# Contexts turned by VectorE instead of TensorE, a third value piece before the first scores, a shorter list of matmuls in the tail

### What does this kernel compute?

```python
q = (layernorm(x) @ Wq + bq)                      # 2 x 128 x 512
kv = (ctx @ Wkv + bkv)                            # 2 x 2048 x (512 keys, 512 values), 16 heads of 32
scores = einsum('bhqd,bhkd->bhqk', q, k) / sqrt(32)
attn = softmax(scores, axis=2)                    # over the queries
x = x + einsum('bhqk,bhkd->bhqd', attn, v) @ Wo + bo
x = x + self_attention(layernorm(x))              # 4 local heads, 12 global heads
x = x + mx_quantised_linear(layernorm(x))
```

### What was edited?

- The context load of units 1 to 7 comes in four parts of 32 partitions, in packets of 128 elements, so that each 32x32 block has its channels in its columns. VectorE turns each chunk of 128x512 in place in 32x32 blocks (`turn`), ScalarE copies the high part (`split_turned`), VectorE subtracts it (`turned_low`). Unit 0 is still transposed by TensorE. Chunk k now holds the channels 4p + k, and Wkv is loaded in the same order.
- Unit 1 is turned in slots 0 to 3, unit u + 2 in slots 9, 11, 13 and 15 of unit u; each low part follows one slot later. The first value piece of a unit waits for the low part of its last chunk.
- The transposes of unit 1 leave the prologue, and V 2 of unit 0 moves from slot 0 to the prologue.
- In the tail the filler matmuls (`keep_clock`) of the last slot and of the last mix are gone, two of the four pieces of batch 0's self projection move from the slots 123 to 126 behind the last output projection in place of five fillers, the causal mask and the bias of batch 1 are added by matmuls, two copies go from VectorE to ScalarE, and the last steps of the self attention are reordered.

```diff
-PROLOGUE = ([("T", c, 0) ...] + [("K", m, 0) ...] + [("T", c, 1) for c in range(C)]
-            + [("V", t, 0) for t in range(2)])
+TURN = {c: (c, 1) for c in range(C)}
+TURN.update({slot_of(u, 2 + c // 2, 1 + 2 * (c % 2)): (c, u + 2) for u in range(UNITS - 2) for c in range(C)})
+PROLOGUE = ([("T", c, 0) for c in range(C)] + [("K", m, 0) for m in range(C)]
+            + [("V", t, 0) for t in range(3)])
-SELF = range(123, 127)
+SELF = (123, 125)
-KEEP_CLOCK = range(127, ALL_SLOTS)
...
+        ctx_blocks = ctx_in.rearrange("b (n d j) (i r) -> n b i d j r", n=UNITS_PER_B, d=D, i=HG)
+        blocks_raw = raw[:].rearrange("p t (q r) -> p (t q) r", r=P)
+        natural_raw = raw[:].rearrange("p t (m k) -> p t k m", k=C)
+        chunk_raw = raw[:].rearrange("p t (q a k) -> p k (t q) a", k=C, a=D)
...
-                sp.wait_ge(piece, NUM["T", C - 1, u - 1] + 1)
-                sp.dma_start(raw[:], context(u)).then_inc(ctx_loaded, 16)
+                if u == 1:
+                    sp.wait_ge(piece, NUM["T", C - 1, 0] + 1)
+                else:
+                    sp.wait_ge(turned_lo, turned_at(C - 1, u - 1))
+                for i in range(HG):
+                    sp.dma_start(blocks_raw[head_rows(i)], ctx_blocks[u % UNITS_PER_B, u // UNITS_PER_B, i]
+                                 ).then_inc(ctx_loaded, 16)
...
+            def split_turned(c, u):
+                act.wait_ge(turned, turned_at(c, u))
+                if u >= 2:
+                    act.wait_ge(piece, NUM["K", C - 1, u - 2] + 1)
+                nc.scalar.activation(ctxT_hi[:, u % 2, c].rearrange("p (j d) -> p j d", d=D), chunk_raw[:, c], ACT.Copy
+                                     ).then_inc(turned_hi, 1)
...
+                    if kind == "V" and index == 0:
+                        pe.wait_ge(turned_lo, turned_at(C - 1, u))
...
+            def turn(c, u):
+                if c == 0:
+                    dve.wait_ge(ctx_loaded, 16 * HG * u)
+                nc.vector.transpose(chunk_raw[:, c], chunk_raw[:, c]).then_inc(turned, 1)
+
+            def turned_low(c, u):
+                dve.wait_ge(turned_hi, turned_at(c, u))
+                low, high = (a[:, u % 2, c].rearrange("p (j d) -> p j d", d=D) for a in (ctxT_lo, ctxT_hi))
+                nc.vector.tensor_tensor(low, chunk_raw[:, c], high.bitcast(F32), ALU.subtract).then_inc(turned_lo, 1)
...
+                if g - 1 in TURN:
+                    turned_low(*TURN[g - 1])
                 if t == 0 and q:
                     dve.wait_ge(exped, UT * q)
                     nc.vector.reciprocal(rsums[:, (q - 1) % 2], sums[:, (q - 1) % 2]).then_inc(summed, 1)
+                if g in TURN:
+                    turn(*TURN[g])
...
             cross(1, range(C - 2, C - 1))
-            keep_clock(2, proj[1], xt_filler)
             for t in range(UT):
                 pe.wait_ge(last_scaled, t + 1)
                 ins = mix_tile(last, t)
-                if t < UT - 1:
-                    keep_clock(1, proj[1], xt_filler)
             ins.then_inc(mixed, 1)
             keep_clock(1, proj[1], xt_filler)
             cross(1, range(C - 1, C))
-            keep_clock(5, proj[1], xt_filler)
+            self_proj(0, range(C // 2, C))
...
+            dots_mask()
             dots(1)
```

More of the change, by code:

```diff
@@ L51, in plan_pieces @@
         if u == 0:
-            plan[slot_of(0, 0, 0)] = ("V", 2, 0)
             plan[slot_of(0, 0, 2)] = ("V", 3, 0)
@@ L65, in plan_pieces @@
             plan[slot_of(u, 3, 2)] = ("V", 3, u + 1)
-        if u + 2 < UNITS:
-            for c in range(C):
-                plan.setdefault(slot_of(u, 2 + c // 2, 3), []).append(("T", c, u + 2))
     for r, g in enumerate((19, 35, 51, 67)):
@@ L73, in plan_pieces @@
         plan[g] = ("Y", t, UNITS - 1)
-    return {g: pieces if isinstance(pieces, list) else [pieces] for g, pieces in plan.items()}
+    return plan
 PLAN = plan_pieces()
-PROLOGUE = ([("T", c, 0) for c in range(C)] + [("K", m, 0) for m in range(C)] + [("T", c, 1) for c in range(C)]
-            + [("V", t, 0) for t in range(2)])
-ORDER = PROLOGUE + [p for g in sorted(PLAN) for p in PLAN[g]]
+TURN = {c: (c, 1) for c in range(C)}
+TURN.update({slot_of(u, 2 + c // 2, 1 + 2 * (c % 2)): (c, u + 2) for u in range(UNITS - 2) for c in range(C)})
+PROLOGUE = ([("T", c, 0) for c in range(C)] + [("K", m, 0) for m in range(C)]
+            + [("V", t, 0) for t in range(3)])
+ORDER = PROLOGUE + [PLAN[g] for g in sorted(PLAN)]
 NUM = {piece: n for n, piece in enumerate(ORDER)}
@@ L242, in perceiver_block @@
         bank_of = {("T", c, 0): (proj[0], proj[1], score[2], score[3])[c] for c in range(C)}
-        bank_of.update({("T", c, 1): (score[2], score[3], proj[0], proj[1])[c] for c in range(C)})
+        bank_of.update({("K", m, 0): (proj[0], proj[1], score[2], score[3])[m] for m in range(C)})
         for n, piece_key in enumerate(p for p in ORDER if p not in bank_of):
@@ L288, in perceiver_block @@
         piece, hi, drained = sem("piece"), sem("hi"), sem("drained")
+        turned, turned_hi, turned_lo = sem("turned"), sem("turned_hi"), sem("turned_lo")
         scored, maxed, exped = sem("scored"), sem("maxed"), sem("exped")
@@ L300, in context, with turned_at, weight_in_fours @@
             return ctx_rows[u % UNITS_PER_B, u // UNITS_PER_B]
+        ctx_blocks = ctx_in.rearrange("b (n d j) (i r) -> n b i d j r", n=UNITS_PER_B, d=D, i=HG)
+        blocks_raw = raw[:].rearrange("p t (q r) -> p (t q) r", r=P)
+        natural_raw = raw[:].rearrange("p t (m k) -> p t k m", k=C)
+        chunk_raw = raw[:].rearrange("p t (q a k) -> p k (t q) a", k=C, a=D)
+        def turned_at(c, u):
+            return C * (u - 1) + c + 1
+        def weight_in_fours(w):
+            return w.rearrange("(p k) n -> p k n", k=C)
         def weight(w):
@@ L333, in _, with load_wkv @@
         def _(sp):
[L335 to L339, removed]
-            def reload_raw(u):
-                sp.wait_ge(piece, NUM["T", C - 1, u - 1] + 1)
-                sp.dma_start(raw[:], context(u)).then_inc(ctx_loaded, 16)
+            def reload_raw(u):
+                if u == 1:
[5 more added lines that the diff above has]
+                                 ).then_inc(ctx_loaded, 16)
+            def load_wkv(n, cols):
+                sp.dma_start(wkv_raw[:, :, cols], weight_in_fours(xWkv)[:, :, cols]).then_inc(wkv_loaded[n], 16)
             def move_keys(m, u):
@@ L366, in move_queries @@
                                  ).then_inc(q_moved[b], 16)
+            sp.dma_start(raw[:], context(0)).then_inc(first_loaded, 16)
+            load_wkv(0, slice(0, 2 * P))
+            sp.dma_start(xt[:], x.rearrange("b p e -> p b e")).then_inc(x_loaded, 16)
+            load_wkv(1, slice(2 * P, E))
+            sp.dma_start(wq, weight(xWq)).then_inc(wq_loaded, 16)
             reload_raw(1)
-            sp.dma_start(wkv_raw[:, :, E:], weight(xWkv)[:, :, E:]).then_inc(wkv_loaded[2], 16)
+            load_wkv(2, slice(E, 2 * E))
             move_keys(0, 0)
@@ L378, in _ @@
             move_queries(0, q_hi_places[4:], q_hi[:, 0])
-            reload_raw(2)
             sp.wait_ge(cols_ready, 2)
@@ L384, in _ @@
             for g in range(ALL_SLOTS):
[L385 to L388, removed]
+                if g in PLAN and PLAN[g][0] == "K":
+                    move_keys(*PLAN[g][1:])
+                if g in TURN:
+                    c, u = TURN[g]
+                    if c == C - 1 and u + 1 < UNITS:
                         reload_raw(u + 1)
-                    if kind == "T" and index == C - 1 and u + 1 == UNITS:
-                        sp.wait_ge(piece, NUM[kind, index, u] + 1)
+                    if c == C - 1 and u + 1 == UNITS:
+                        sp.wait_ge(turned_lo, turned_at(c, u))
                         sp.dma_start(wo_sb[1], weight(xWo)).then_inc(w_loaded["o", 1], 16)
@@ L550, in _ @@
                                      ).then_inc(xT_out, 1)
-            for c in range(C):
-                split_T(c, 1)
             for n in range(C, 2 * C):
@@ L611, in dots_exp @@
                 for j in range(LH):
-                    ins = nc.scalar.activation(dots_sb[b][:, j], dots_sb[b][:, j], ACT.Exp,
+                    src = dots_bank[b][:, j * P:(j + 1) * P] if b else dots_sb[b][:, j]
+                    ins = nc.scalar.activation(dots_sb[b][:, j], src, ACT.Exp,
                                                bias=small[:, 4, j:j + 1], accum_out=small[:, 5, j:j + 1])
@@ L652, in _ @@
             for g in range(ALL_SLOTS):
-                pieces = PLAN.get(g, ())
-                if len(pieces) == 2:
-                    split_T(*pieces[0][1:])
                 exps(g)
[L658 to L662, removed]
+                if g in PLAN and PLAN[g][0] == "K":
+                    split_K(*PLAN[g][1:])
+                if g in TURN:
+                    split_turned(*TURN[g])
                 if g == NORM_T_OUT:
@@ L685, in _ @@
             norm_T_out(1)
```

(83 more changed lines are left out.)

### What does the profiler show before the change?

The page is one execution under the profiler, slowest core; times in us unless marked ns, Lnnn a source line. Parts: engine busy times, 40 slices in busy tenths (PEclk is TensorE's granted clock), DMA queues, the critical chain, the costliest instruction groups (busy, mean ns, idle before and its releaser), DMA issues.

```text
span 363.5 us, 7690 instructions
## 1 busy us (share of the span) xinstructions
PE 353.2 (97%) x2731; PEld 282.1 (78%) x2731; DVE 237.8 (65%) x439; ACT 251.8 (69%) x1160; POOL 51.6 (14%) x60
## 2 busy tenths in 40 slices
PE   7999999999999999999999999998999999999896
PEld 7778788888888888888886888687888888655555
DVE  2886577776876687678652854374655665439994
ACT  3466488878887788788875787486898898913400
POOL 7003011112012111111111120011111111100000
PEclk9999999999999999999999999999999999999999
DMA  7994703364446435553636654383534444900001
GB/s 285 379 198 112 273 0 86 96 201 115 108 99 207 103 95 180 159 159 92 202 91 196 202 151 142 88 286 73 165 89 105 100 110 118 344 12 2 1 0 58
DMA packets 27926, 49.79 MB, mean 137 GB/s; under 512 B 4712, under 2 KB 8048, under 8 KB 26864
## 3 DMA queue, kind: packets, MB, share of 16 engines
q1 hardware_dynamic: 27872, 49.30, 46.9%
q10 hardware_dynamic: 16, 0.00, 0.0%
HBM read 23.60 MB, written 0.52 MB: 66 GB/s over the span
## 4 chain that ended last, share of the span: by engine, by line
PE 85%; DVE 8%; ACT 4%; issue 1%; DMA 1%; SPq 1%; POOL 0%; POOLq 0%; DVEq 0%; ACTq 0%
PE score L798 13%; PE att L805 8%; PE proj L727 7%; PE proj L729 7%; PE proj L728 7%; PE proj L717 7%; PE proj L718 7%; PE proj L719 7%; PE proj L708 4%; ACT ex L648 2%; PE score L772 2%; PE score L742 2%; DVE kS L1135 1%; PE proj L742 1%; PE att L742 1%
## 5 line engine op out<-in xcount | busy, mean ns | idle before, releaser
L648 ACT ACTIVATE ex<-score,negmax 128x128 f32<-128x128 f32 x512 | 181.4, 381 | 42.1 <-DVE negmax L1337 40.9
L1337 DVE TENSOR_REDUCE negmax<-score 128x4 f32<-128x512 f32 x128 | 87.4, 686 | 62.6 <-PE score L798 62.4
L648 ACT ACTIVATION_READ_ACCUMULATOR ex<-score,negmax 128x1 f32 x512 | 111.9, 219 | 0.0
L457 POOL TENSOR_TENSOR vn<-v,rsums 128x512 f32<-128x512 f32 x31 | 35.7, 1153 | 238.4 <-DVE rsums L1348 238.4
L727 PE MATMUL proj<-wkv_hi,ctxT_hi 128*128 128x512 f32 (+1 forms) x144 | 53.4, 371 | 0.0
L729 PE MATMUL proj<-wkv_hi,ctxT_lo 128*128 128x512 f32 (+1 forms) x144 | 53.2, 369 | 0.0
L728 PE MATMUL proj<-wkv_lo,ctxT_hi 128*128 128x512 f32 (+1 forms) x144 | 53.1, 369 | 0.0
L717 PE MATMUL proj<-ctxT_hi,wkv_hi 128*128 128x512 f32 x128 | 50.7, 396 | 2.3 <-DVE kS L1135 1.2
L718 PE MATMUL proj<-ctxT_lo,wkv_hi 128*128 128x512 f32 x128 | 50.7, 396 | 0.0
L719 PE MATMUL proj<-ctxT_hi,wkv_lo 128*128 128x512 f32 x128 | 50.6, 395 | 0.0
L798 PE MATMUL score<-q1S,kS 128*128 128x256 f32 x192 | 36.7, 309 | 0.0
(11 more groups left out here) (250 smaller groups left out, 434.1 us busy)
## 6 DMA issues: line engine op xcount, KB each, us to landing
raw<-in_ctx SPq DMA_DIRECT2D x8, 1024.0 KB, 5.1
kS<-k_hi SPq DMA_DIRECT2D x120, 64.0 KB, 2.0
kS<-k_hi SPq DMA_DIRECT2D x60, 128.0 KB, 2.4
kS<-k_lo SPq DMA_DIRECT2D x58, 128.0 KB, 2.3
ex<-in_L_xattn_Wkv SPq DMA_DIRECT2D x2, 512.0 KB, 6.8
v<-in_L_xattn_Wq SPq DMA_DIRECT2D x1, 1024.0 KB, 9.7
ex<-in_L_xattn_Wkv SPq DMA_DIRECT2D x1, 1024.0 KB, 9.7
fw<-in_L_ffn_weight SPq DMA_DIRECT2D x1, 1024.0 KB, 8.1
```

The costliest lines, as they stand in the source:

```text
L457: nc.gpsimd.tensor_tensor(vn[:, q % 2].rearrange("p t (j d) -> p t j d", j=HG), v[:, u % 2, :, m * P:(m + 1) * P].rearrange("p t (j d) -> ...
L648: ins = nc.scalar.activation(ex[:, q % 2, t, j], score[t][:, j * TQ:(j + 1) * TQ], ACT.Exp, bias=negmax[:, t, j:j + 1], accum_out=sums[:, ...
L1337: nc.vector.tensor_reduce(negmax[:, t], score[t][:].rearrange("p (j q) -> p j q", j=HG), AX.X, ALU.max, negate=True).then_inc(maxed, 1)
```

### How long did it take before?

| what | value |
|---|---|
| median of the timed runs | 365.76 us |
| profiled execution, its time and its span | 365.28 us, 363.5 us |
| TensorE busy, share of the chain that ended last | 353.2 us (97%), 85% |
| VectorE busy / ScalarE busy | 237.8 us (65%) / 251.8 us (69%) |
| context transposes on TensorE (128 of 128x128), mean of one | 0.27 us |
| `negmax`, 128x512 on VectorE, mean | 0.686 us |
| key copy to `k_hi`, 128x512 on ScalarE, mean | 0.70 us |
| query projection runs; first scores start | 24.76 to 31.83 us; 37.91 us |
| 1 MB context load, issue to landing, median | 5.1 us |
| granted TensorE clock, every slice of the page | full |

### Did it help?

Change in run time: +8.3%.

The changed kernel took 395.98 us (median) against 365.74 us of the kernel before, measured side by side: a ratio of 1.083, with a 95% interval of 1.079 to 1.087. It is slower by 30.2 us, where I had predicted a gain of 6. The profiled execution has a span of 392.9 us against 363.5.

What follows compares the result with a forecast made beforehand. TensorE was taken to bound the slots. From 365.8 us, minus 10.0 for transposes, plus 1 for stalls, plus 6 at the start, minus 3.2 in the tail gave 359.6; predicted 359.5 us, between 355.5 and 364.5.

Steps and rivals of the forecast that it cites:

- A turn costs 0.7 to 0.8 us, estimated from the 0.69 us pass over 128x512.: In the slots, VectorE pays for the removed transposes with 28 turns, each estimated at 0.7 to 0.8 us.
- strongest way to the other side: Turns taking some 2 us make VectorE the bound, 33 us or more a unit: about 369 us; slower had chance 0.10.
- VectorE fits, it bunches a little: 1 us of stalls.: In a unit, VectorE rises from 25 of 34 us to about 28 of 32, bunching in the last two quarters: 1 us.
- The clock stays, as TensorE stays busy.: In the tail without fillers, a lower TensorE clock could add time, but TensorE stays mostly busy; no size given.
- The start loses 6 us.: Unit 1's first value piece waits for four rounds of about 2.7 us, beginning near 51.5 instead of 45.5: 6 us more.
- 24 groups of transposes leave, 10.0 us.: In units 2 to 7, 24 transpose groups at 0.42 us each leave TensorE's slots: about 10.0 us less.
- The tail gains 3.2 us.: In the tail, removed fillers and moved self projection give 2.5 us, the mask pass leaving VectorE's chain 0.7: 3.2 less.

### Why was the prediction wrong?

**The main cause.** The kernel is 30.2 us slower because the turned chunk is read and written as every fourth float, 16 bytes apart. Each pass over 128x512 then takes 1.08 to 1.12 us instead of 0.64 to 0.70: the turn and the low part on VectorE and the high copy on ScalarE. With that one view changed to contiguous runs of 32 floats, the same number of elements, the turn, the high copy and the low part fell to 0.70, 0.64 and 0.69 us and the kernel to 366.19 us, beside 366.18 for the kernel before. (In that run the channels of the units 1 to 7 no longer match the rows of Wkv; it shows the time only.) The Trainium skill, page "SBUF — State Buffer", section "Specifications (TRN2)", says that SBUF has 16-byte cachelines and that an access needs at least two hits in a line for full bandwidth. One float in each 16 bytes is one hit, and this case's trace agrees: 1.12 against 0.70 us for the turn.

**"A turn costs 0.7 to 0.8 us, estimated from the 0.69 us pass over 128x512."** This is the step that failed. The row that I took the price from, the maximum, reads contiguous floats. The price was right for runs of 32 (0.70 us) and wrong for the view in the diff (1.12 us). The same step left the high copy and the low part at their old price, though they read the same view; before, ScalarE and VectorE read the transposes out of PSUM in 0.61 and 0.69 us. My strongest way to the other side did name elements 16 bytes apart, but priced the turn alone, at 2 us, as VectorE's load, and ended at 369 us; the 2 us came from no row.

**"VectorE fits, it bunches a little: 1 us of stalls."** This step rests on the one before and had the largest error in time. At the measured prices of turn and low part VectorE's load would have been 25.1 + 4 x 1.12 + 4 x 0.39 = 31.1 us of 32 in a unit, no longer a comfortable 28. But the busy share was also the wrong measure. What has to fit is a serial chain: turn on VectorE, high copy on ScalarE, low part on VectorE, with the maximum, the drains and a quantisation step of the same slots in between on VectorE and the exponentials on ScalarE. Four slots of this chain take 10.8 us where TensorE needs 8.2, and the deficit is paid at the first value piece of the next unit: 16.3 us of waits in the units 2 to 5. Batch 0's row norm sits in the same queue and made TensorE wait once more, for 3.7 us. That it is a chain and not one engine's load is shown by two runs: with only ScalarE's copy in contiguous runs 13.1 us came back, with only VectorE's passes 16.5, and by a third: with 17.7 us of VectorE's quantisation work taken out, 7.4 us came back. Even with every pass in contiguous runs, at a load of 25.1 + 4 x 0.70 = 27.9 us, 3.6 us of these waits remained.

**"The clock stays, as TensorE stays busy."** I looked for low clocks in the tail, where it stayed at 1.00. With dummy matmuls in the five waits for value pieces the clock behind them was 1.00 and the kernel took 389.16 us, so the clock was worth 7 us. The Trainium skill, page "TensorE: Matmul & The Clock Gate", section "What's actually happening", gives an idle TensorE 1.2 GHz and a busy one 2.4 GHz; the trace agrees: right behind the wait of unit 1 successive matmuls of 128x512 start 0.43 us apart, and at full clock 0.23 us apart.

**"The start loses 6 us."** The mechanism was right in the main, four rounds before the first turned value piece, and the size too small. Maximum and exponentials, which I had in every round, were on the chain in the first one only; from then on a round was turn, copy and low part, 3.25 us where I had 2.7. (My 39.3 us and four rounds of 2.7 also make 50.1 and not the 51.5 that I wrote.) The piece began at 53.96 us instead of 45.5, and its quarter's mix (mix 0) came 10.0 us late, the rest being the low clock. With contiguous runs the piece began at 50.8 us, a little before my 51.5, and still the mix came 8.0 us late. So most of this loss is in the schedule, one chunk a slot behind the first scores, and in the clock behind the wait, and not in the stride.

**"24 groups of transposes leave, 10.0 us."** The price held: between the mixes of the first two quarters (mix 0 to 1) the time fell from 8.65 to 8.21 us, 0.44 for a group. But it can only be kept where TensorE is the bound. From mix 0 to mix 30, over 30 of the 32 quarters, the kernel with contiguous runs took 259.6 us and the kernel before 264.8; 1.1 of these 5.2 us are the tail's (264.8 to 263.7 with the tail change alone), so about 4 of the 10 us arrived. The quarter of unit 5's wait alone took 12.5 us in that run, at a granted clock of 0.86, instead of 8.2: 2.0 us of it was the wait.

**"The tail gains 3.2 us."** Nearly: 2.3 us with the tail change alone. Up to the last row statistics (batch 1's, behind the cross attention) the removed fillers and the moved self projection brought 3.2 us after mix 0 (2.5 counted), 1.1 before mix 30 and 2.1 behind it; the 0.7 us for the mask pass did not arrive, since the value matmuls and ScalarE's queue came onto the chain, 1.3 us more.

Together for the kernel with contiguous runs: 8.0 (start) - 5.2 (mix 0 to 30) - 0.8 (to the end) = 2.0 us more span than before in the profiled execution, which was 1.1 us above the median of its ten runs; the medians are equal (366.19 and 366.18 us). The stride adds the rest. So the right price for the turn alone would not have saved the forecast: at that price the kernel took 6.6 us more than the 359.6 of my sum, for the start, the clock and the waits that the sum had too small or at nothing.

### What carries over to other kernels?

Price a pass by rows with the same access, not only the same shape: ask for each operand how many bytes lie between neighbouring elements, and give every later reader of a strided layout the same surcharge. When work is moved off a saturated engine, lay the replacement out as a chain across the engines, slot by slot, and compare its period with the slot, since two engines at 70% each over the whole span can still form a chain that is too long (here VectorE was busy for 91% and ScalarE for 80% of the slots with turned chunks). A wait of TensorE then costs twice, once as itself and once as low clock behind it.

A chunk of contiguous runs holds, by the views in the diff, the channels 128i + 32k + a instead of 4p + k (partition p = 32i + a), so with Wkv and unit 0 in that order the contiguous view should give a correct kernel. That was not run; what it would gain over the kernel before is open, as the times above were equal.

### What did the runs show of the hardware?

- A stride of 16 bytes on 32-bit elements slowed both engines by about the same: 0.70 to 1.12 us for the 32x32 turn in place (read and write strided), 0.69 to 1.08 us for a VectorE subtraction with one strided input of two, 0.64 to 1.12 us for a ScalarE copy with a strided input. That one strided input cost about as much as a strided input and output was new to me.
- The 32x32 turn of 128x512 floats in place takes 0.70 us, no more than VectorE's other passes over this shape (0.69 us).
- After waits of about 4 us each (16.3 us in four, 3.7 in a fifth) and of 10.9 us TensorE's granted clock was 0.55 to 0.72 over the next 4 to 6 us; with dummy matmuls in the five waits for value pieces it was 1.00 behind them.
- Loading a unit in four parts of 32 partitions with 512-byte rows landed in a median of 5.1 us a part, against 5.1 us for the whole megabyte in one load before; no engine waited for it.
